# A two-layer relational graph kernel with attention: the rows of edges by destination fetched in 391 shared columns instead of 416 padded chunks

### What does this kernel compute?

```python
def _rgcn_conv(x, W, Wroot, b, src, dst, etype):
    xs = x[src]
    seg = dst * R + etype
    sums = jax.ops.segment_sum(xs, seg, num_segments=N * R)
    cnt = jax.ops.segment_sum(jnp.ones_like(xs[:, 0]), seg, num_segments=N * R)
    mean = (sums / jnp.maximum(cnt, 1.0)[:, None]).reshape(N, R, -1)
    return x @ Wroot + b + jnp.einsum('nrd,rde->ne', mean, W)
...
h = jnp.maximum(_layernorm(x), 0.0)
x = x + rgcn(relu(rgcn(h, W1, Wroot1, b1)), W2, Wroot2, b2)
h = jnp.maximum(_layernorm(x), 0.0)
x = x + gat(h, W, Wl, Wr, b, edge_index)   # softmax weights by source, 4 heads, elu
```

### What was edited?

- Layers one and two fetch the sorted edges in 391 columns of 128 without padding. A chunk still belongs to one tile; where two tiles meet in a column, both chunks read the same fetched column, each with its own one-hot matrix. There are still 416 chunks.
- `column_table` on VectorE, four transposes and four products on TensorE, and a copy on ScalarE turn the chunks' row numbers into the 391 columns' row numbers before the first fetch.
- The ring has 32 buffers. TensorE reads the place of each chunk's column into a register (`place_of`, four a group) and waits for a column number fixed at build time (`COLUMN`), the highest that the chunk can have. A fetch waits for the chunk `c + 1 - RING + LAST` to be summed.
- The blocks of the destination order on TensorE go from 48 to 52; the indirect stores from 200 to 184.
- The membership table by source is made tile by tile in two buffers, with 25 further comparisons in layer one.
- Each of the three edge lists is loaded in pieces of 112, 15 and 1 rows instead of 127 and 1.

```diff
-    DST_BLOCKS = 48
+    DST_BLOCKS = 52
     SCATTERED = BLOCKS - DST_BLOCKS
...
+    NCOL = -(-E // P)
+    RING = 32
+    DUE = [-(-((k + 1) * E // TILES // P + k + 1) // 4) for k in range(TILES)]
+    COLUMN = [min(NCOL - 1, j - max(k for k in range(TILES) if k * E // TILES // P + k <= j)) for j in range(CHUNKS)]
+    assert NCOL - 1 + LAST < USED <= CHUNKS and NCOL > RING
+    def landings(c, layer):
+        return layer * len(range(c % RING, NCOL, RING)) + c // RING + 1
     DUE3 = [-(-((k + 1) * USED // LAST) // 4) for k in range(LAST)] + [-(-USED // 4)]
...
+                for a, b in ((0, EP - 16), (EP - 16, EP - 1)):
+                    sp.dma_start(to[a:b, :], column[a * EC:b * EC].rearrange("(p c) -> p c", c=EC)).then_inc(e_in, 16)
                 sp.dma_start(to[EP - 1:EP, 0:REAL], column[(EP - 1) * EC:E].unsqueeze(0)).then_inc(e_in, 16)
...
+            def gather_rows(layer, used):
+                for c in range(NCOL):
+                    last = c + 1 - RING + LAST
+                    if c % 2 == 0 and last >= 0:
+                        pool.wait_ge(used, last // 2 + 1)
+                    pool.indirect_dma_start(
+                        out=ring_rows[layer][:, c % RING, :], out_offset=None, in_=y_dram[layer],
+                        in_offset=bass.IndirectOffsetOnAxis(ap=by_dst.idx[:, c:c + 1], axis=0)
+                    ).then_inc(landed[c % RING], 16)
...
+            pe.wait_ge(row_ready, 1)
+            for b in range(4):
+                last = pe.transpose(order_ps[0:QUARTER, b * P:(b + 1) * P], row_of[:, b * QUARTER:(b + 1) * QUARTER],
+                                    ident[:, :])
+            last.then_inc(row_turn, 1)
+            pe.wait_ge(rowT_done, 1)
+            pe.wait_ge(columns_ready, 1)
+            for b in range(4):
+                last = pe.matmul(order_ps[:, 0:NCOL], row_turned[:, b * P:(b + 1) * P], column_of[:, b, :],
+                                 start=(b == 0), stop=(b == 3))
+            last.then_inc(compacted, 1)
...
-            def sum_pair(g, h, layer, added, done):
-                p = 2 * g + h
-
-                at_least(pe, added, 2 * (p - 2))
-                for v in range(2):
-                    s = ring_slot(g, 2 * h + v)
-                    pe.wait_ge(landed[s], 16 * (g // 4 + 1 + layer * TURNS))
-                    last = pe.matmul(sum_ps[p % 3][:, v * D:(v + 1) * D], hot[:, s, :], rows[:, s, :],
-                                     start=True, stop=True)
-                last.then_inc(done, 1)
+            def sum_group(g, layer, added, done):
+                places = loaded(PE, place_of[0:1, 4 * g:4 * g + 4], RING - 1)
+                for h in range(2):
+                    p = 2 * g + h
+                    at_least(pe, added, 2 * (p - 2))
+                    for v in range(2):
+                        j = 2 * p + v
+                        if j == 0 or COLUMN[j] > COLUMN[j - 1]:
+                            pe.wait_ge(landed[COLUMN[j] % RING], 16 * landings(COLUMN[j], layer))
+                        last = pe.matmul(sum_ps[p % 3][:, v * D:(v + 1) * D], hot[:, ring_slot(g, 2 * h + v), :],
+                                         ring_rows[layer][:, bass.ds(places[2 * h + v], 1), :].rearrange("p a c -> p (a c)"),
+                                         start=True, stop=True)
+                    last.then_inc(done, 1)
...
+            def column_table():
+                link(dve.tensor_copy(tot_i[:, 0:TILES], first[:, :]))
+                link(dve.tensor_scalar(tot_i[:, 0:TILES], tot_i[:, 0:TILES], SHIFT, None, ALU.arith_shift_right))
+                link(dve.tensor_tensor(first[:, :], tot_i[:, 0:TILES], rank[:, :], ALU.add))
+                for b in range(4):
+                    link(dve.tensor_scalar(chunk_col[:, b:b + 1], lane_no[:, :], float(b * QUARTER), None, ALU.add))
+                    link(dve.tensor_scalar(junk[:, :], first[:, :], chunk_col[:, b:b + 1], None, ALU.is_le, ALU.add,
+                                           accum_out=of_col[:, b:b + 1]))
+                link(dve.drain())
+                link(dve.tensor_tensor(of_col[:, :], chunk_col[:, :], of_col[:, :], ALU.subtract))
+                link(dve.tensor_scalar(of_col[:, :], of_col[:, :], 1.0, None, ALU.add))
+                for b in range(4):
+                    link(dve.tensor_scalar(column_of[:, b, :], iota16[0:QUARTER, 0:NCOL], of_col[0:QUARTER, b:b + 1],
+                                           None, ALU.is_equal))
+                dve.nop().then_inc(columns_ready, 1)
...
+            def place_table():
+                link(dve.tensor_scalar(place_of[:, :], ranked_ids[:, 0:CHUNKS], 5, None, ALU.arith_shift_right))
+                link(dve.scalar_tensor_tensor(out=place_of[:, :], in0=place_of[:, :], scalar=-1.0,
+                                              in1=iota16[0:1, 0:CHUNKS], op0=ALU.mult, op1=ALU.add))
+                link(dve.tensor_scalar(place_of[:, :], place_of[:, :], RING - 1, None, ALU.bitwise_and))
+                dve.nop().then_inc(placed, 1)
...
+                if n == 0:
+                    link(dve.tensor_copy(row_of[:, :], o.idx[:, :]))
+                    dve.nop().then_inc(row_ready, 1)
                 link(dve.tensor_scalar(empty[:, :], slot2_i[:, :], 0.0, None, ALU.is_equal))
...
+                    dve.wait_ge(compacted, 1)
+                    link(dve.tensor_copy(o.idx[:, 0:NCOL], order_ps[:, 0:NCOL]))
+                    dve.nop().then_inc(idx_done, 1)
                 dve.nop().then_inc(order_done, 1)
...
+                    if (s - PLACE_AT) % 2 == 0:
+                        link(scan(by_src, k))
+                    else:
+                        link(take(by_src, k))
+                        if k < LAST:
+                            link(member(by_src, k + 1))
```

More of the change, by code:

```diff
@@ L181, in build_gnn @@
         start = sb("start", [P, TILES], F32)
+        rank = sb("rank", [P, TILES], F32)
+        ends, ends_i = sb("ends", [P, 2], F32), sb("ends_i", [P, 2], I32)
+        number_col = sb("number_col", [P, 1], F32)
+        chunk_col, of_col = sb("chunk_col", [P, 4], F32), sb("of_col", [P, 4], F32)
         spans = (lists[0:TILES, 0:3, :].rearrange("p a c -> p (a c)")[:, 0:2 * (CHUNKS + TILES)]
@@ L199, in build_gnn @@
         by_dst, by_src = orders
+        place_of = by_dst.chunk[0:1, :].bitcast(I32)
+        ranked_ids = by_src.tid
         loc16 = sb("loc16", [P, CHUNKS], F16)
@@ L205, in build_gnn @@
         empty = weight
-        cols = sb("cols", [P, 8 * CHUNKS + 3 * 8 * P], F32)
+        SPACE, ROWS = 8 * CHUNKS + 3 * 8 * P, 16 * D
+        arena = sb("arena", [P, SPACE + ROWS + YC * 512 + KH * R * D], F32)
+        cols = arena[:, 0:SPACE]
+        row_part = arena[:, SPACE:SPACE + ROWS]
+        rows = row_part.rearrange("p (s c) -> p s c", c=D)
+        ystage = arena[:, SPACE + ROWS:SPACE + ROWS + YC * 512].rearrange("p (n c) -> p n c", c=512)
+        w_sb = arena[:, SPACE + ROWS + YC * 512:].rearrange("p (k c) -> p k c", k=KH)
+        ring_rows = [arena[:, a:a + RING * D].rearrange("p (s c) -> p s c", c=D) for a in (SPACE + ROWS - RING * D, SPACE)]
+        row_of = row_part[:, 0:CHUNKS]
+        row_turned = row_part[0:QUARTER, CHUNKS:CHUNKS + 4 * P]
+        column_of = row_part[0:QUARTER, CHUNKS + 4 * P:CHUNKS + 4 * P + 4 * NCOL].rearrange("p (b c) -> p b c", b=4)
         wide = cols[0:EP, 0:8 * CHUNKS].bitcast(F16).rearrange("p (s c) -> p s c", c=CHUNKS)
@@ L210, in build_gnn @@
                                      .rearrange("p (b l u) -> p b l u", b=4, u=4) for k in range(3))
-        member_size = TILES * CHUNKS // 4
-        for n, o in enumerate(orders):
-            o.member = cols[0:EP, n * member_size:(n + 1) * member_size].bitcast(U8).rearrange("p (k c) -> p k c", c=CHUNKS)
         relation = cols[:, 0:CHUNKS * R // 2].bitcast(F16).rearrange("p (c r) -> p c r", r=R)
-        assert CHUNKS * R // 2 <= member_size
+        by_dst.member = cols[0:EP, 0:TILES * CHUNKS // 4].bitcast(U8).rearrange("p (k c) -> p k c", c=CHUNKS)
+        by_src.member = (cols[0:EP, CHUNKS * R // 2:CHUNKS * R // 2 + CHUNKS // 2].bitcast(U8)
+                         .rearrange("p (k c) -> p k c", c=CHUNKS))
+        by_dst.members, by_src.members = TILES, 2
+        assert CHUNKS * R // 2 + CHUNKS // 2 <= SPACE + ROWS - RING * D
         arhs = cols[:, 0:16 * AW].rearrange("p (s c) -> p s c", c=AW)
         arows = cols[:, 16 * AW:16 * (AW + TW)].rearrange("p (s c) -> p s c", c=TW)
-        rows = sb("rows", [P, 16, D], F32)
-        ystage = sb("ystage", [P, YC, 512], F32)
         hot = sb("hot", [P, 16, P], F32)
@@ L254, in build_gnn @@
         biased = sem("biased")
-        landed = [sem(f"landed{s}") for s in range(16)]
+        row_ready, row_turn, rowT_done = sem("row_ready"), sem("row_turn"), sem("rowT_done")
+        columns_ready, compacted, placed = sem("columns_ready"), sem("compacted"), sem("placed")
+        landed = [sem(f"landed{s}") for s in range(RING)]
```

(127 more changed lines are left out.)

40 lines of the change are left out of this document (22 added, 18 removed).

### What did one profiled run look like?

One profiled execution on the slowest core, in us unless ns is written; L12 is line 12 of the kernel. 1 busy time (PEld: TensorE's weight loads), 2 busy tenths in 40 slices (PEclk: granted clock), 3 DMA queues, 4 the chain that ended last, 5 costly groups with the idle time before them and its releaser, 6 DMA issues.

```text
span 2028.2 us, 30634 instructions
## 1 busy us (share of the span) xinstructions
PE 1654.7 (82%) x7413; PEld 1058.4 (52%) x7413; DVE 1505.1 (74%) x4749; ACT 841.0 (41%) x2268; POOL 1409.7 (70%) x1456
## 2 busy tenths in 40 slices
PE   3999998289889988897777877777668888888886
PEld 1456655155555555553444444444356665656664
DVE  5989976366667776755888888888647777777776
ACT  1432465144445444453555555555123223222322
POOL 0067777677777777773777777777667777777774
PEclk7999999699989999998999999999867778887777
DMA  5322212245555655553333333333311111111111
GB/s 158 130 97 93 74 58 86 57 134 158 152 145 152 158 149 150 156 157 99 105 107 107 107 106 107 107 106 107 93 23 34 36 34 34 36 34 34 36 34 26
DMA packets 105645, 191.51 MB, mean 94 GB/s; under 512 B 34920, under 2 KB 46546, under 8 KB 105474
## 3 DMA queue, kind: packets, MB, share of 16 engines
q0 software_dynamic: 59712, 123.94, 25.1%
q1 hardware_dynamic: 45762, 65.61, 9.0%
HBM read 132.63 MB, written 56.81 MB: 93 GB/s over the span
## 4 chain that ended last, share of the span: by engine, by line
POOL 46%; issue 17%; PE 13%; DMA 10%; DVE 10%; SPq 2%; DVEq 1%; ACT 0%; POOLq 0%; ACTq 0%
POOL rows L395 22%; POOL cols L395 14%; POOL slots L382 10%; DMA rows<-y_rows,dst_idx 7%; PE bank L518 5%; DMA cols<-attention_rows,src_idx 3%; DVE acc L1031 2%; PE bank L427 2%; DVE lists L876 2%; PE turn L446 1%; PE turn L444 1%; SPq L304 1%; DVE lists L880 1%; DVE cols L1169 1%; PE bank L621 1%
## 5 line engine op out<-in xcount | busy, mean ns | idle before, releaser
L395 POOL DMA_INDIRECT rows<-y_rows,dst_idx x832 | 802.5, 965 | 282.0 <-issue 226.6
L518 PE MATMUL bank<-rows,hot 128*128 128x256 f32 x1664 | 492.5, 410 | 186.2 <-DMA rows<-y_rows,dst_idx 114.3
L395 POOL DMA_INDIRECT cols<-attention_rows,src_idx x416 | 401.4, 965 | 143.1 <-issue 119.2
L518 PEld LDWEIGHTS bank<-rows,hot 128*128 128x128 f32 x1664 | 282.3, 192 | 388.7 <-DMA rows<-y_rows,dst_idx 127.4
L1031 DVE TENSOR_TENSOR acc<-bank,acc 128x256 f32 (+1 forms) x832 | 352.1, 423 | 88.0 <-issue 31.3
L621 PE MATMUL bank<-cols,hot 128*128 128x260 f32 x832 | 319.9, 523 | 84.1 <-DVE acc L1031 83.8
L427 PE MATMUL bank<-w_sb,hT 128*128 128x512 f32 x700 | 337.8, 612 | 19.8 <-DMA w_sb<-in_L_gnn_W 15.9
L382 POOL DMA_INDIRECT slots<-scatter_list x200 | 203.3, 1016 | 169.7 <-DVE scatter_list L903 106.0
L621 PEld LDWEIGHTS bank<-cols,hot 128*128 128x128 f32 x832 | 189.4, 253 | 172.8 <-issue 115.0
L1031 DVE TENSOR_TENSOR xb<-bank,xb 128x256 f32 x416 | 175.5, 422 | 69.1 <-PE bank L518 20.4
L646 ACT ACTIVATE cols<-cols,src_hi 128x128 f16<-128x128 f16 x392 | 145.8, 563 | 175.8 <-DVE cols L913 175.6
(11 more groups left out here) (193 smaller groups left out, 1995.1 us busy)
## 6 DMA issues: line engine op xcount, KB each, us to landing
y_rows<-ystage SPq DMA_DIRECT2D x200, 256.0 KB
rows<-y_rows,dst_idx POOLq DMA_INDIRECT x832, 2.8
cols<-attention_rows,src_idx POOLq DMA_INDIRECT x416, 2.5
w_sb<-in_L_gnn_W SPq DMA_DIRECT2D x16, 256.0 KB, 4.7
slots<-scatter_list POOLq DMA_INDIRECT x200
out<-rows SPq DMA_DIRECT2D x24, 128.0 KB
xb<-in_x SPq DMA_DIRECT2D x1, 1280.0 KB, 10.2
xb<-in_x SPq DMA_DIRECT2D x1, 1152.0 KB
```

Source lines behind the costliest of these rows:

```text
L395: pool.indirect_dma_start(out=ring[:, s, :], out_offset=None, in_=table, in_offset=bass.IndirectOffsetOnAxis(ap=o.idx[:, c:c + 1], axis=0) ...
L518: last = pe.matmul(sum_ps[p % 3][:, v * D:(v + 1) * D], hot[:, s, :], rows[:, s, :], start=True, stop=True)
```

### What were the times without the change?

| what | time or share |
|---|---|
| median of the timed runs | 2031.47 us |
| the profiled execution / its span | 2030.33 us / 2028.2 us |
| busy: TensorE / VectorE / ScalarE / GpSimd | 82% / 74% / 41% / 70% |
| mean granted TensorE clock of full speed | 0.906 |
| indirect stores of the prelude, first and last start | 108.7 and 374.7 us |
| row fetches of both layers, first and last start | 382.7 and 1461.3 us |
| last fetch of layer one / first of layer two | 911.65 / 937.96 us |
| attention fetches, first and last start | 1478.8 and 2005.6 us |
| one of the permuting products on TensorE (eight in a block) | 345 ns |
| chain of waits by engine: GpSimd / issue / TensorE / DMA / VectorE | 46% / 17% / 13% / 10% / 10% |

### What did the forecast say?

The prediction took GpSimd's fetches to bound layers one and two, and TensorE's permutation to decide the prelude: 2031 - 25 - 26 - 17 = 1963 us, plus 4 for ring stalls, gave 1967 us, range 1945 to 1998 us.

### What happened to the run time?

Faster: a run takes 0.87% less time than it did.

The kernel after takes 2013.61 us (median of 4 runs, 2011.76 to 2013.72) against 2031.05 us before: a ratio of 0.9913 (95% interval 0.9896 to 0.9930), 17.4 us faster. The forecast was 1967 us, with 1945 to 1998 us as its range.

The account below looks back on a forecast made before the run.

Parts of the forecast that it names:

- GpSimd sets the pace: Layers one and two: GpSimd's fetches bound both; 25 fetches fewer a layer, 31 us each, counted as 25 and 26 us.
- Both fit, barely: TensorE's 4.4 us a group in layer one and VectorE's 4.3 us in layer two fit the new 4.73 us.
- the strongest way to a slower kernel: TensorE's register loads and addresses exposed before each group's products, 1 us or more; about 2070 us; slower had chance 0.05.
- The prelude's savings: Before the first fetch: list loads 10 to 14 us less, scatter 21 us less, partly filled by added work; net 17 us.
- TensorE's sorting: Prelude: TensorE's permutation now decides when the slots are ready; four more permuted blocks take some 11 us of TensorE.
- The cautious waits of the ring: Early in a layer a fetch waits for the chunk seven before it; 4 us added for stalls.
- Attention: The third stage keeps its 416 fetches and its time.

### Why was the prediction wrong?

The main cause of the outcome: in layer one TensorE and VectorE work in turn on each group of four chunks, and the change put its new work there, so that the layer became 21.7 us longer where 25 us less were forecast. The kernel came out 17.4 us faster (2013.6 us against 2031.05; 1967 forecast), as the prelude took 25.1 us less and layer two 11.4 us less. TensorE's register read for the place of each chunk's column cost 22.8 us: with the places as constants layer one took 554.1 us instead of 576.9, and the kernel 1988.7 us instead of 2013.6. VectorE's further comparisons cost 10 us: 24 of the 25, added to the kernel before with 25 fetches a layer left out, took layer one from 543.3 to 553.8 us. The fetches saved gave back only 12 us there. 555.2 - 11.9 + 22.8 + 10.5 is 576.6 us; 576.9 were measured. Each term comes from one profiled execution and the layer repeats to about 4 us, so that the closeness is in part luck. The medians of the whole kernel tell the same: 26.3 us less by the fetches left out, 7.5 more by the comparisons, 24.9 more by the register work and, from the profiles, 25.1 less in the prelude give 2012 us.

Point by point:

- **"GpSimd sets the pace": true, but only by 2%.** The forecast took 25 fetches of 1.25 us off each layer, discounted to 25 and 26 us. With nothing but those fetches left out of the kernel before, layer one fell by 11.9 and layer two by 13.0 us. GpSimd was the first limit, TensorE and VectorE the second, hardly behind: in layer two a group took 5.05 us on average before and 4.93 us after, from the first to the last of TensorE's sums, where GpSimd alone would allow 4.73.
- **"Both fit, barely" is the step that failed.** It set the busy time of TensorE in layer one (4.4 us a group) and of VectorE in layer two (4.3 us) against the new time of a group, 4.73 us, and took the difference for slack. Busy time leaves out register loads, address steps and the waits of one add for the add before it (20.2 us from 960 to 1420 us of layer two in the kernel after). VectorE at 86% was full: when 0.26 us of its work a group were left out, layer two fell from 529.5 to 511.1 us, until GpSimd paced it. In layer one TensorE was about 88% busy and VectorE 69% before the change (400 to 900 us), and both stand in one loop: the products of a pair wait for VectorE's adds (77.1 us in all in layer one after), the adds for the products. Work added to VectorE lengthened the layer in full: with the comparisons made twice, 10.1 us of work, it grew by 9.5 us. With half of TensorE's products with the root matrix left out, 11 us of work, it shortened by 7.5 us.
- **The register work was seen and priced at nothing.** The forecast named it as the strongest way to a slower kernel, at 1 us or more a group, and left it out of the sum. It is one load of four values and four address steps, 0.55 us a group, and 0.22 us of that told in layer one. In layer two, which TensorE does not pace, it cost nothing that can be seen: 529.5 us with it and without it. So the slower kernel did not come about, but the term belonged in the sum.
- **VectorE's comparisons were not in the sum at all.** They were in the diff, 25 times 0.42 us.
- **The prelude's savings were named rightly and mis-sized.** 17 us were forecast, 25.1 measured. The edge lists' loads took 4.52 to 7.66 us each to issue in 127 rows and 0.79 to 0.98 us in 112 and 15; VectorE's wait of 18.9 us for them went as a whole, and the first indirect store starts at 89.1 instead of 108.7 us, 19.6 us earlier where 10 to 14 were expected. From the first to the last indirect store 16 fewer issues saved 17.4 us, where 21 were expected, so the last one starts 37 us earlier. Turning the chunks' row numbers into the columns' ate part of that: from the start of their copy (349.0 us) to the first fetch (357.6 us) it is 8.6 us, where 5 were counted. The stored slots still came last, 4.49 us after VectorE was ready for them; the forecast had TensorE's sorting decide. The Trainium skill, "DMA: Bandwidth & Descriptors", section "Why a DMA increments its semaphore by 16 and not by 1", says that a copy is spread over the largest number of DMA engines up to 16 that divides the slowest dimension of both of its sides, so that 127 partitions go to a single one; by that rule 112 go to all 16. The issue times given fit that, but no record here shows which engines moved the rows.
- **The cautious waits of the ring** (early in a layer a fetch waits for the chunk seven before it), for which 4 us were added, cost nothing that can be seen in layer one: the kernel after with constant places took 554.1 us there, and the kernel before, with its old ring, the fetches left out and the comparisons added, 553.8 us. TensorE waited for fetched rows 17.1 us in both layers together; GpSimd waited 45.4 us for TensorE, most of it because of the slow layer one, as its wait from 360 to 880 us fell from 34.7 to 7.2 us once the places were constants.
- **Attention**, which the change leaves alone, came out 3.3 us shorter in the profiled executions (549.3 and 546.0 us). In the other six kernels, where it is the same work, it took 545.8 to 548.5 us; the difference stays open and may be no more than the repeat.
- **Two small sums of the forecast are off, and neither moves its result.** 416 fetches of 0.965 + 0.3 us are 526 us, not 522; and 5.4 and 5.2 us a group instead of 5.04 add 54 us over the two layers, not 60, which with the earlier start ends near 2068 us.

What holds layer one at 543 us with fewer fetches, when GpSimd would allow about 517 (492 us of fetches and the 25 us that lie, in the kernel before, between the last fetch of layer one, at 912.90 us and not at 911.65, and the first of layer two), was not taken apart further than this: VectorE's work counts in it in full, TensorE's in good part. ScalarE, for whose one-hot matrices TensorE waited 16.8 us there, was not varied.

### What carries over to other kernels?

Before counting the saving of the engine that paces a stage, find what the second one can do: not by its busy share but by its full sequence, register loads and waits for itself included. Here the second limit lay 2% behind the first, so most of a 6% cut in the fetches was not to be had. When an address comes newly from a register, put a term for the load and the address steps into the sum; a place for the load where the reading engine has slack may save it, which was not tried here. And where two engines wait for each other group by group, an instruction that either gains is likely to show in the time, even where that engine is under 70% busy.

### What did the runs show of the hardware?

- A load of four register values from on-chip memory took 0.332 us on TensorE and 0.34 us on VectorE, and a step of 0.055 us went before each product of the sums whose address came from a register. Neither is in an engine's busy time.
- The transposes and products that turn the chunks' row numbers into the columns' ran slowly. TensorE had idled 7.8 us before them, and the granted clock of this stretch was 0.57:

```profile
346.00:358.00 12.00, 6.35 (x12) 3.19 (x12) 5.18 (x13) 0.60 (x1) 0.36 (x1) 0.57 0.00 1
```

```profile
349.60 1.07 PE L551 MATMUL bank<-ident,arena 128*104 128x128 f32 x4 [7.77 <-DVEq L1086]
351.35 5.28 PE L557 MATMUL bank<-arena 104*128 104x391 f32 x8 [0.69 <-ACT arena L752]
```

One of the eight passes took 0.66 us for 391 columns; in layer one, at a granted clock of 0.98, four passes of 512 columns take 1.72 us, which is 0.33 us for 391. That is the level of 1.2 GHz against that of 2.4 GHz. By this estimate the eight passes, which the first fetch waits for, took 2.6 us longer.
